# Moving the down layer ahead of the adapter's first product in TensorE's order: a fused adapter and feed-forward kernel on one core

**Profiler page.** How to read it: one execution, slowest core, us unless ns; L and a number is a source line. 1 busy time by engine, 2 the same in 40 slices (tenths; PEclk the granted TensorE clock), 3 DMA queues, 4 the chain that set the end, 5 groups by cost and what they waited for, 6 DMA issues and landing times.

```text
span 779.4 us, 10642 instructions
## 1 busy us (share of the span) xinstructions
PE 762.1 (98%) x3418; PEld 631.0 (81%) x3418; DVE 516.7 (66%) x1064; ACT 347.4 (45%) x601; POOL 466.2 (60%) x401
## 2 busy tenths in 40 slices
PE   8999999999999999999999999999999999999996
PEld 7878887888878888788887888878887888888885
DVE  6676874678556894578837798277874778646115
ACT  3454445434445344534445444444445434443432
POOL 5766654675647756386644855548654676646444
PEclk9999999999999999999999999999999999999999
DMA  9930000310012000137212200022000110001001
GB/s 325 407 126 1 1 0 1 122 41 0 1 56 82 27 1 1 70 115 276 81 55 68 95 0 1 3 95 68 1 1 1 64 45 1 0 12 43 1 0 54
DMA packets 17049, 45.70 MB, mean 59 GB/s; under 512 B 2274, under 2 KB 2530, under 8 KB 16098
## 3 DMA queue, kind: packets, MB, share of 16 engines
q1 hardware_dynamic: 16274, 43.67, 15.4%
q10 hardware_dynamic: 720, 1.31, 0.6%
HBM read 36.59 MB, written 8.39 MB: 58 GB/s over the span
## 4 chain that ended last, share of the span: by engine, by line
PE 91%; DVE 4%; issue 2%; ACT 1%; DMA 1%; POOL 0%; ACTq 0%; DVEq 0%; POOLq 0%
PE acc L751 15%; PE acc L753 15%; PE acc L752 14%; PE ps_h L751 14%; PE ps_h L753 14%; PE ps_h L752 14%; PE ps L751 2%; PE ps L753 2%; PE ps L752 2%; DVE xt L525 1%; DVE rows L607 1%; DMA xt_raw<-in_xT 1%; ACT ps_h L434 1%; PE ps_h L823 0%; DVE x1t L590 0%
## 5 line engine op out<-in xcount | busy, mean ns | idle before, releaser
L274 POOL TENSOR_TENSOR wi<-w_raw,wi 128x512 fp32r<-128x512 f32 x128 | 165.4, 1293 | 257.0 <-ACT wi L418 256.9
L433 ACT ACTIVATE h<-ps_h,bi_now 128x512 fp32r<-128x512 f32 x126 | 86.9, 690 | 372.3 <-PE ps_h L753 372.2
L595 DVE TENSOR_TENSOR h<-ps_h,h 128x512 fp32r<-128x512 f32 x126 | 87.0, 691 | 198.5 <-ACT ps_h L434 197.6
L751 PE MATMUL acc<-wo,h 128*128 128x512 f32 x512 | 199.2, 389 | 0.0
L752 PE MATMUL acc<-wo,h 128*128 128x512 f32 x512 | 199.2, 389 | 0.0
L753 PE MATMUL acc<-wo,h 128*128 128x512 f32 x512 | 199.2, 389 | 0.0
L751 PE MATMUL ps_h<-x1t,wi 128*128 128x512 f32 (+1 forms) x512 | 197.7, 386 | 0.4 <-DVE x1t L590 0.2
L752 PE MATMUL ps_h<-x1t,wi 128*128 128x512 f32 (+1 forms) x512 | 197.5, 386 | 0.0
L753 PE MATMUL ps_h<-x1t,wi 128*128 128x512 f32 (+1 forms) x512 | 197.5, 386 | 0.0
L280 POOL TENSOR_TENSOR wo<-w_raw,wo 128x512 fp32r<-128x512 f32 x128 | 165.9, 1297 | 7.1 <-ACT wo L424 7.1
L584 DVE STREAM_TRANSPOSE ps<-rows 32x128 f32<-32x128 f32 x448 | 144.2, 322 | 5.7
(11 more groups left out here) (129 smaller groups left out, 584.6 us busy)
## 6 DMA issues: line engine op xcount, KB each, us to landing
w_raw<-in_w SPq DMA_DIRECT2D x32, 512.0 KB, 8.5
rows<-in_x SPq DMA_DIRECT2D x32, 256.0 KB, 2.8
out<-rows SPq DMA_DIRECT2D x32, 256.0 KB, 2.0
xt_raw<-in_xT SPq DMA_DIRECT2D x7, 1024.0 KB, 4.8
vec<-in_vec SPq DMA_DIRECT2D x2, 768.0 KB, 10.7
xt_raw<-in_xT ACTq DMA_DIRECT2D x4, 256.0 KB, 6.1
vec<-in_vec SPq DMA_DIRECT2D x1, 512.0 KB, 6.6
down_raw<-in_down ACTq DMA_DIRECT2D x1, 256.5 KB, 2.7
```

The source lines that it names most:

```text
L274: pool.tensor_tensor(slot[:, 1], w_raw[:, c, 0, :].rearrange("p (k i) -> p k i", k=KD), slot[:, 0].bitcast(F32), ALU.subtract).then_inc(wi ...
L433: act.activation(h[:, c % H_RING, 0, :], bank, ACT.Gelu, bias=bias)
L595: dve.tensor_tensor(h[:, c % H_RING, 1, :], hidden_bank(t, c), h[:, c % H_RING, 0, :].bitcast(F32), ALU.subtract).then_inc(h_split, 1)
L751: pe.matmul(out, left[0], right[0], start=start, stop=False)
```

**Timings so far.**

- time, median of 3 runs: 781.45 us (781.15 to 781.71)
- the profiled execution: time: 781.23 us
- its span: 779.4 us
- TensorE busy: 762.1 us, 98% of the span
- VectorE busy: 516.7 us, 66%
- GpSimd busy: 466.2 us, 60%
- ScalarE busy: 347.4 us, 45%
- mean granted TensorE clock: 0.998

**Reference program.**

```
x: (2, 2048, 512)                                   # 2 batch entries, 4096 tokens in all
# adapter, A = 128
hid = gelu(x @ down_W.T + down_b)                   # 512 -> 128
dom = hid @ expert_W[i].T + expert_b[i] + domain_emb[i]
x1  = layernorm(dom @ up_W.T + up_b + x) * ln_gamma + ln_beta
# feed-forward, 512 -> 2048 -> 512
h   = gelu(x1 @ Wi[e] + bi[e])
y   = layernorm(h @ Wo[e] + bo[e] + x1) * gamma[e] + beta[e]
```

**Patch.** In the steps c = 0 and 1 of every tile that has a next one, `down_layer(t, c)` is called ahead of the two `adapter_down`, and no longer behind them. Nothing is added or removed.

```diff
@@ -868,7 +868,7 @@
                         up_layer(t, c + 2, parity)
                     elif more:
                         up_layer(t + 1, c + 2 - CH, 1 - parity)
-                    if early:
+                    if early or more and c in (0, 1):
                         down_layer(t, c)
                     if more and c in (0, 1):
                         adapter_down(t + 1, 2 * c)
```

**Forecast.** PE bounds the kernel, busy 762.1 of 779.4 us; only its stops on xt_rest can go. Profiled 781.23 less 7.0 for six stops is 774.2, plus 0.2 for the median gives 774.45 us; own range 773.8 to 775.3, whole range 773.6 to 776.4.

**Outcome.** The kernel now needs 0.92% less time.

| | before | changed |
|---|---|---|
| median of 5 runs | 781.71 us (781.15 to 781.77) | 774.38 us (773.78 to 774.47) |
| the profiled execution: time, span | 781.23, 779.4 us | 774.38, 772.6 us |
| TensorE busy | 762.1 us, 98% | 760.2 us, 98% |
| time PE waited for xt_split | 6.1 us, 7 times | 0.7 us, once |

The changed kernel takes 0.9908 of the time of before, with a 95% interval of 0.9897 to 0.9919. That is 7.2 us less by this ratio, 7.3 by the two medians. The forecast was 774.45.

What follows compares the result with a forecast made beforehand.

Steps and rivals of the forecast that it cites:

- The two ways to the sum: Loss from six stops, tiles 1 to 6: idle plus restart costs gave 6.9 us, tile starts against dense pace 7.0.
- Pricing a stop by start times: Tile 1's stop costs 1.00 us: 0.73 idle, 0.16 for the matmul before it, 0.10 slow restart.
- The cover in step 0: Down layer ahead of adapter_down leaves xt_rest 1.95 us to spare in tile 1, 1.5 us in tile 3.
- The bound for the second pair: If POOL's wi_rest caught step 1's xt_rest: 1.0 us more, leaving 2.9 of 3.9 us; by the rule 1.29, leaving 2.6.
- Late next: After step 0, adapter_down k = 0 ends 1.7 us later, delaying later work; no cost on PE, cover 2 to 4 us.
- thinnest margin: ACT, after hidden's gelu, wi_round and wo_round, is free 0.3 us ahead of gelu of chunk 4.
- rival 1: Cover only partial: a wait returns on xt_split or sum1_ready, 0.3 to 0.5 us a tile; 776.3 to 777.5 us; 7 in 100.
- back in its old place relative to PE: DVE catches up using 0.75 us idle per step ahead of h_rest, back in place by 158.84.
- a stop that moves to sum1_ready: Rival 3: the whole stop moves to the down layer, held by sum1_ready; 781.4 us, no change; 2 in 100.
- a backlog on DVE that reaches PE: Rival 4: h_rest of chunk 4 late makes up_layer(t, 6) wait; at 6 us late, 786 us; 2 in 100.
- The jump on PE: Rival 2: PE's loop jump comes into the open, three jumps costing 4.2 us; 778.7 us; 3 in 100.
- the last lines: The prediction's closing chances for a 0.2%, 1.6 us threshold: faster 0.95, within it 0.03, slower 0.02.

Runs made afterwards that it cites:

- n = 3: Three extra DVE reductions ahead of the first xt_rest in tiles 1 to 6: order before 793.39 us, changed order 776.15 us.
- n = 5: Changed order with five extra DVE reductions ahead of the first xt_rest in tiles 1 to 6: 783.77 us.

**Why the prediction was right, point by point.**

**The bound and the size of the stops.** The two ways to the sum gave 6.9 and 7.0 us; the tile starts gave 7.10 and the medians 7.2 by the ratio. Pricing a stop by start times (1.00 us in tile 1) and not by its idle time alone (0.73) mattered: idle time alone adds up to 5.4 us. The mechanism was right, and so was the size. That the forecast of 774.45 lies 0.07 us from the median of 774.38 is luck: the runs of the changed kernel spread over 0.7 us, and the kernel before came out at 781.71 and not 781.45.

**The cover in step 0.** Put at 1.95 us in tile 1 and 1.5 us in tile 3, and the experiments on lateness bear it out from both sides: n = 3 holds in tile 1, and n = 5 breaks it by 0.5 us.

**What POOL does to xt_rest.** The prediction took it from two rows; moving POOL's instruction showed it. The rule of the Trainium skill that was set beside it ("SBUF — State Buffer", "Who interferes with whom") holds here in kind: with POOL idle the pair takes 1.28 us and not 2.34. Two inputs alone don't make the clash: take_acc reads one of its two from acc, which is in PSUM, and its four instructions take 2.47 us beside POOL's wi_rest of step 0 (129.54 to 130.80), which is the same 0.6 us from one to the next as in an undisturbed pair of xt_rest. The bound for the second pair, 1.0 us more by the trace or 1.29 by the rule, wasn't put to the test: wi_rest came at 137.65, 0.1 us ahead of the pair's end, and the pair took 1.37 us.

**Late next.** The second xt_rest pair, hidden, gelu and h_rest of chunk 4 came where they were put. The thinnest margin, ACT's 0.3 us ahead of gelu of chunk 4, held with 0.41 us; rival 1 says that every margin is 1.5 us or more and passes over this one. One thing was off without harm: DVE was to be back in its old place relative to PE by h_rest of chunk 6, before at 158.84. That row stands at 158.89, where 158.84 + 0.25 - 1.02 = 158.07 would be in place. It was caught up one step later, at 164.21 against 164.97. A part of the delay is POOL again: in step 4 the centering pass of out_rows (L557) took 1.29 us, where the same pass took 0.74 before, and ended 0.54 us behind POOL's wi_rest, as the first xt_rest does behind wo_rest.

```profile
155.44 1.29 DVE L557 SCALAR_TENSOR_TENSOR rows<-rows,mv,vec 128x512 f32<-128x512 f32 x1
```

```profile
154.91 1.28 POOL L274 TENSOR_TENSOR wi<-w_raw,wi 128x512 fp32r<-128x512 f32 x1
```

**Rivals.** A partial cover, a stop that moves to sum1_ready and a backlog on DVE that reaches PE show in no row. The jump on PE costs nothing that the trace shows: the six tiles are 92.48 us apart on average and tile 1, without a jump at its start, takes 92.48 too. That it can't come into the open was argued from where the stop stands and is now seen. The pause of DVE at its jump is real and measured. By the chances of the cases themselves, faster had 0.86 + 0.07 + 0.03 = 0.96 and no change 0.02, and not the 0.95 and 0.03 of the last lines; nothing hangs on it.

**What was superfluous.** The text gave step 1 as much room as step 0. It is worth nothing here.

**What to carry to other kernels.**

When the bounding engine stops for a short, late product, look for work of its own that is already free to run and put it first; price the cover by start times and check what the moved work itself waits for. Then making the late engine faster is worth nothing until the cover is used up (4.3 us with the old order, nothing measurable with the new one). Ask for every stop of a pattern by itself what it is: of seven that looked alike, four had one cause, two another, and one most likely a third.

**What was not expected of the hardware.**

**A longer stop can take TensorE's clock with it.** With n = 3 in the order of before, PE stood idle for 3.25 us in tile 3. The timeline around the stop, and the granted clock in stretches of two us (it stands behind POOL's share, then the DMA share and GB/s):

```profile
320.88 0.39 PE L759 MATMUL ps_h<-x1t,wi 128*128 128x512 f32 x1
324.52 0.79 PE L757 MATMUL ps<-xt,down_w 128*128 128x512 f32 x1 [3.25 <-DVE xt L527]
325.11 0.63 PE L758 MATMUL ps<-xt,down_w 128*128 128x512 f32 x1
325.53 0.63 PE L759 MATMUL ps<-xt,down_w 128*128 128x512 f32 x1
...
329.80 0.52 PE L757 MATMUL acc<-wo,h 128*128 128x512 f32 x1
330.16 0.39 PE L758 MATMUL acc<-wo,h 128*128 128x512 f32 x1
```

```profile
320.00:322.00 2.00, 1.27 (x6) 0.73 (x4) 0.57 (x2) 0.69 (x2) 1.32 (x2) 1.00 0.00 0
322.00:324.00 2.00, 0.00 (x0) 0.00 (x0) 1.93 (x4) 0.54 (x1) 0.00 (x0) 0.81 0.01 4
324.00:326.00 2.00, 1.48 (x4) 1.20 (x5) 1.67 (x4) 0.00 (x0) 0.00 (x0) 0.50 0.00 0
...
330.00:332.00 2.00, 2.00 (x9) 1.62 (x9) 1.84 (x2) 0.00 (x0) 1.88 (x2) 0.98 0.76 303
```

The granted clock fell to 0.50, the level of 1.2 GHz, during the stop and came back near 330. Matmuls started every 0.43 us meanwhile. From the first matmul behind the stop, thirteen starts took 330.16 - 324.52 = 5.64 us and not 2.95: 2.7 us on top of the stop. In tile 5, behind a stop of 3.15 us, nine starts took 3.74 and not 2.04: 1.7 more. The sum for that kernel: 8.0 us more idle time on xt_split (13.4 against 5.4) and 4.4 us of slow matmuls are 12.4, and its profiled execution took 793.67, 12.0 more than the 781.65 beside it.

With n = 5 and the changed order a stop of 2.09 us idle did the same in tile 3:

```profile
323.57 0.69 PE L757 MATMUL ps<-xt,down_w 128*128 128x512 f32 x1 [2.09 <-DVE xt L527]
324.05 0.63 PE L758 MATMUL ps<-xt,down_w 128*128 128x512 f32 x1
```

Nine starts took 327.31 - 323.57 = 3.74 us here too, 1.7 us lost. In tile 5 the stop was as long, and the clock fell only after PE had made six matmuls at full pace:

```profile
513.30 0.49 PE L757 MATMUL ps<-xt,down_w 128*128 128x512 f32 x1 [2.08 <-DVE xt L527]
...
514.56 0.39 PE L759 MATMUL ps<-xt,down_w 128*128 128x512 f32 x1
...
515.16 0.63 PE L758 MATMUL ps_h<-x1t,wi 128*128 128x512 f32 x1
```

```profile
514.00:516.00 2.00, 2.00 (x8) 1.57 (x7) 1.49 (x3) 1.64 (x3) 0.00 (x0) 0.71 0.00 0
516.00:518.00 2.00, 2.00 (x6) 1.61 (x5) 1.76 (x5) 0.66 (x2) 1.72 (x2) 0.50 0.28 41
```

Nor did such stops cost the clock in every execution, as far as the spans tell. The ten executions with n = 5 stand in three groups: three with spans of 780.0 to 780.2 us and a mean granted clock of 0.998, six with 781.6 to 781.7 and 0.995 to 0.996, and the profiled one with 783.6 and 0.994. The steps between them are about the price of one fall, 1.7 us. Without any fall the stops alone give 774.4 + 6.1 + 6 x 0.26 = 782.1 us, which is what the three took (782.07 to 782.19). So the stops of 2.1 us seem to have brought two falls, one or none; only the profiled execution has a timeline that shows it.

The stops of 1.7 us with n = 3 in the order of before, in the tiles 1, 2, 4 and 6, and those of 0.7 to 1.2 in the kernel before left the clock at 1.00. What decides whether the clock falls stays open. So a stop's price did not grow in step with its length here, and a kernel whose stops are short has more to lose by making them longer than its dense time tells.
